# Decay attention scores from 12-bit parts of q and k in single-pass matmuls, with the modulation folded into the same program

**Profiler page.** How to read it: one execution, slowest core, us unless ns; L and a number is a source line. 1 busy time by engine, 2 the same in 40 slices (tenths; PEclk the granted TensorE clock), 3 DMA queues, 4 the chain that set the end, 5 groups by cost and what they waited for, 6 DMA issues and landing times.

```text
span 3798.0 us, 76821 instructions
## 1 busy us (share of the span) xinstructions
PE 3505.4 (92%) x22284; PEld 1580.5 (42%) x22284; DVE 2880.3 (76%) x5857; ACT 2720.7 (72%) x4962; POOL 1429.4 (38%) x1236
## 2 busy tenths in 40 slices
PE   3898988989649999999999999999999999999997
PEld 2555555555424333333333333333333333333333
DVE  3656566566337888888788888878888888888884
ACT  1655555555416888888788888878888888888886
POOL 2333333333233333345433334543343444333432
PEclk9999999999857999999899999999999999999999
DMA  1000000000134443443334444443433444434331
GB/s 29 9 17 10 17 12 14 17 10 16 32 49 60 61 68 60 62 73 66 68 61 68 60 62 73 69 69 60 66 61 61 73 74 68 65 60 64 60 61 35
DMA packets 165189, 191.85 MB, mean 51 GB/s; under 512 B 34672, under 2 KB 89200, under 8 KB 164736
## 3 DMA queue, kind: packets, MB, share of 16 engines
q1 hardware_dynamic: 150784, 184.45, 29.6%
q10 hardware_dynamic: 13952, 1.87, 0.3%
HBM read 23.66 MB, written 8.44 MB: 8 GB/s over the span
## 4 chain that ended last, share of the span: by engine, by line
PE 60%; DVE 4%; ACT 3%; issue 3%; POOL 1%; DMA 0%; ACTq 0%; DVEq 0%; SPq 0%; POOLq 0%
PE b_ps L1473 23%; PE b_ps L1502 18%; PE b_ps L1455 5%; PE b_ps L1546 3%; DVE b_mx L1258 3%; PE b_ps L1554 2%; PE b_ps L1540 2%; PE b_ps L1526 2%; PE b_ps L1533 2%; ACT b_nrows L1394 1%; ACT b_prob L1362 1%; PE b_ps L1510 1%; PE b_ps L1487 1%; ACT b_xi L1341 1%; DVE b_nm L1266 0%
## 5 line engine op out<-in xcount | busy, mean ns | idle before, releaser
L1258 DVE TENSOR_REDUCE b_mx<-b_ps 128x1 f32<-128x512 f32 x3072 | 1956.3, 684 | 341.2 <-PE b_ps L1473 316.2
L1362 ACT ACTIVATE b_prob<-b_ps 128x512 f32<-128x512 f32 x3072 | 1661.5, 595 | 310.4 <-PE b_ps L1487 300.9
L1473 PE MATMUL b_ps<-b_kst,b_qst 48*128 48x512 f32 x3072 | 1152.4, 455 | 39.8 <-DVE b_mx L1258 25.7
L1487 PE MATMUL b_ps<-b_qst,b_kst 50*128 50x512 f32 x3072 | 1150.5, 451 | 2.6 <-ACT b_prob L1362 2.6
L1473 PEld LDWEIGHTS b_ps<-b_kst,b_qst 48*128 48x128 f32 x3072 | 474.0, 188 | 910.6 <-DVE b_mx L1258 722.9
L1502 PE MATMUL b_ps<-b_prob,b_vaug 128*32 128x512 f32 x6144 | 829.3, 612 | 0.0
L1169 POOL TENSOR_TENSOR b_qp<-b_qf,b_splitter 128x512 f32<-128x512 f32 x96 | 100.0, 1041 | 1079.8 <-ACT b_qf L1378 1079.8
L1487 PEld LDWEIGHTS b_ps<-b_qst,b_kst 50*128 50x128 f32 x3072 | 476.5, 186 | 20.3 <-ACT b_prob L1362 14.3
L555 DVE TENSOR_TENSOR a_hidden<-a_ps,a_dec 128x512 f32<-128x512 f32 x256 | 174.8, 690 | 237.1 <-PE a_ps L753 136.1
L633 ACT ACTIVATE a_absd<-a_ps 128x512 f32<-128x512 f32 x256 | 152.5, 596 | 225.4 <-PE a_ps L742 203.7
L1502 PEld LDWEIGHTS b_ps<-b_prob,b_vaug 128*32 128x32 f32 x6144 | 121.3, 108 | 270.9 <-issue 178.8
(11 more groups left out here) (215 smaller groups left out, 4748.1 us busy)
## 6 DMA issues: line engine op xcount, KB each, us to landing
b_kst<-b_kp SPq DMA_DIRECT2D x576, 128.0 KB, 4.4
b_qst<-b_qp SPq DMA_DIRECT2D x576, 128.0 KB, 4.3
a_x<-in_x SPq DMA_DIRECT2D x16, 256.0 KB, 3.0
x_mid<-a_xn SPq DMA_DIRECT2D x16, 256.0 KB, 2.3
b_xi<-x_mid SPq DMA_DIRECT2D x16, 256.0 KB, 2.8
b_xo<-x_mid SPq DMA_DIRECT2D x16, 256.0 KB, 2.7
out<-b_hx SPq DMA_DIRECT2D x16, 256.0 KB, 2.3
a_modb<-mod_rows SPq DMA_DIRECT2D x16, 192.0 KB, 3.4
```

What stands on the lines that cost most here:

```text
L1258: ve.tensor_reduce(mx[s % 2][:, k // CH, k % CH:k % CH + 1], s1_bank[(PAIRS * s + k) % SRING], AX.X, ALU.max).then_inc(max_done.sem, 1)
L1362: ac.activation(prob[n % PRING][:, k % 4, :], s2_bank[(PAIRS * s + k) % SRING], ACT.Exp).then_inc(exp_done.sem, 1)
L1473: pe.matmul(s1_bank[(PAIRS * s + k) % SRING], qst[s % RING][rows, h % 4, c * P:(c + 1) * P].bitcast(FP32R), kst[s % RING][rows, h % 4, :]. ...
L1487: pe.matmul(s2_bank[(PAIRS * s + k) % SRING], kst[s % RING][rows, j, c * P:(c + 1) * P].bitcast(FP32R), qst[s % RING][rows, j, :].bitcast( ...
```

**Timings so far.**

| | before |
|---|---|
| median of three runs | 3802.77 us (3788.79 to 3803.64) |
| profiled execution, its own time | 3799.78 us |
| profiled execution, span | 3798.0 us |
| TensorE busy in the span | 3505.4 us (92%) |
| VectorE, ScalarE, GpSimd busy | 76%, 72%, 38% |
| window 400 to 500 us (decay attention): TensorE, VectorE, ScalarE, GpSimd busy | 86.99, 64.47, 57.35, 37.60 us |
| same window: granted TensorE clock, share of the DMA engines | 0.97, 0.03 |

**Computes.**

```python
mod = (_silu(L0_c) @ L0_wmod).reshape(L0_c.shape[0], 6, 1, -1)
sa, ca, ga, sb, cb, gb = (mod[:, 0], ..., mod[:, 5])
h = _layernorm(x, axis=-1) * (1 + ca) + sa
x = x + ga * _L0_attn_ref(h, ...)
h = _layernorm(x, axis=-1) * (1 + cb) + sb
x = x + gb * _L0_ffn_ref(h, ...)

# inside _L0_attn_ref: H = 16 heads, K = 8 features each
phi_q = jax.nn.elu(q) + 1.0
phi_k = jax.nn.elu(k) + 1.0
lam = jax.nn.sigmoid(x_n @ dec_w + dec_b)
# out_i = sum_j prod_{t in (min(i,j), max(i,j)]} lam_t * (phi_q_i . phi_k_j) v_j
out = _lion(phi_q, phi_k, v_ext, lam)
num, den = (out[..., :K], jnp.maximum(out[..., K:], EPS))
x = residual + ((num / den) @ o_w + o_b)
return x + (gelu(_ln(x) @ f1_w + f1_b) @ f2_w + f2_b)
```

**Change tried.** GpSimd still makes `phiq` and `phik`. VectorE now splits each into a high part (the word with its low 12 bits cleared) and the rest, instead of making four masked copies of each. SyncE transfers copy the parts into `qst` and `kst`, so that 48 rows hold high·high, high·low and low·high for two heads, block-diagonal in `qst`. The scores of a unit become two single-pass (FP32R) matmuls with 48 rows and 256 columns. A unit now covers two heads and two chunks of queries; `diff` has two selecting and two subtracting matmuls of 256 columns instead of four of 128 and one of 512; `intra` runs for pairs of units. The buffers `qp`, `kp`, `qst`, `kst` exist once for both sequences in flight. Features are laid out in another order, the weights being reordered once at the start. The modulation runs on the engines' queues of the decay attention instead of in a block of its own, and some constants are awaited later. `STARTS` is new and `HALF` is 41.465 instead of 39.045.

```diff
-HALF = 39.045
+HALF = 41.465
...
-def modulation_phase(nc, a, mod_rows):
...
-        qm = two("qm", [P, LR, T])
-        km3 = two("km", [P, LR - 1, T])
...
+        qp, kp = sb("qp", [P, 2, T]), sb("kp", [P, 2, T])
+        qst, kst = sb("qst", [P, LR, 2, T]), sb("kst", [P, LR, T])
...
         @block.sync
         def _(sync):
+            sync.dma_start(cT, a["c"].rearrange("b d -> d b"), allow_slow_non_contiguous=True).then_inc(mod_loaded, 16)
+            sync.dma_start(wmod, a["wmod"]).then_inc(mod_loaded, 16)
...
+            sync.wait_ge(mod_steps, 11)
+            sync.dma_start(mod_rows, mod.rearrange("b k n -> b (k n)")).then_inc(mod_stored, 16)
+            sync.wait_ge(mod_stored, 16)
...
+            def scores_of_previous(it, p):
+                prior = (it, 0) if p else (it - 1, 1)
+                sync.wait_ge(M.sem[1 - p], M.at(f"scores{LR * CH - 1}", *prior))
+                sync.sem_inc(stacks_free, 1)
+
+            def s_stackq(it, p):
+                scores_of_previous(it, p)
+                sync.wait_ge(V.sem[p], V.at("qlow", it, p))
+                for g in range(2):
+                    for m in range(2):
+                        for i, part in enumerate(Q_PART):
+                            row = 64 * g + 2 * LK * i + LK * m
+                            sync.dma_start(qst[row:row + LK, :, m, :], qp[64 * g + 32 * m:64 * g + 32 * m + 32, part, :]).then_inc(q_stacked, 16)
+
+            def s_stackk(it, p):
+                scores_of_previous(it, p)
+                sync.wait_ge(V.sem[p], V.at("klow", it, p))
+                for g in range(2):
+                    for i, part in enumerate(K_PART):
+                        row = 64 * g + 2 * LK * i
+                        sync.dma_start(kst[row:row + 2 * LK], kp[64 * g:64 * g + 64, part, :]).then_inc(k_stacked, 16)
...
-            def mask_queries(it, p, m):
-                ve.wait_ge(G.sem[p], G.at("phiq", it, p))
-                ve.tensor_scalar(qm[p][:, m, :], phiq[p][:], placemask[:, m:m + 1], None, ALU.mult).then_inc(V.sig(p, f"maskq{m}"), 1)
...
+            def split(it, p, n, whole, parts, stacked, copies):
+                ve.wait_ge(G.sem[p], G.at(f"phi{n}", it, p))
+                ve.wait_ge(stacked, it * (2 * copies) + p * copies + 16)
+                ve.tensor_scalar(parts[:, 0, :].bitcast(INT32), whole[p][:].bitcast(INT32), -4096, None, ALU.bitwise_and).then_inc(V.sig(p, f"{n}high"), 1)
+                ve.wait_ge(V.sem[p], V.at(f"{n}high", it, p))
+                ve.tensor_tensor(parts[:, 1, :], whole[p][:], parts[:, 0, :], ALU.subtract).then_inc(V.sig(p, f"{n}low"), 1)
...
             def diff(it, p, i):
...
-                for m in blocks:
-                    pe.matmul(bank(p, 3)[:, m * P:(m + 1) * P], pick[:, LR * r + m, :], cum3[p][:, cs], start=(m == 0), stop=False, skip_group_check=True)
-                pe.matmul(bank(p, 3), cum3[p][:, cs], unpick[:, LR * r:LR * r + LR, :].rearrange("k m t -> k (m t)"),
-                          start=False, stop=True, skip_group_check=True).then_inc(M.sig(p, f"diff{i}"), 1)
+                out = bank(p, 3).rearrange("p (c m t) -> p c m t", c=2, m=2)
+                for m in range(2):
+                    pe.matmul(out[:, :, m, :], pick[:, LR * (2 * g + m) + r, :], cum3[p][:, both].rearrange("k (c t) -> k c t", c=2),
+                              start=(m == 0), stop=False, skip_group_check=True)
+                for c, cs in enumerate(chunks):
+                    ins = pe.matmul(out[:, c], cum3[p][:, cs], unpick[:].rearrange("k (m r) t -> k r m t", r=LR)[:, r, 2 * g:2 * g + 2],
+                                    start=False, stop=True, skip_group_check=True)
...
             def scores(it, p, i):
...
+                if i == 0:
+                    pe.wait_ge(q_stacked, it * (2 * Q_COPIES) + (p + 1) * Q_COPIES + 16)
+                    pe.wait_ge(k_stacked, it * (2 * K_COPIES) + (p + 1) * K_COPIES + 16)
...
-                pe.wait_ge(V.sem[p], V.at(f"maskk{r}", it, p))
-                pe.matmul(bank(p, i % 2).rearrange("p (m t) -> p m t", m=LR), km[p][r][:, cs], qm[p][:, :, cs], start=True, stop=True).then_inc(M.sig(p, f"scores{i}"), 1)
+                rows_in = slice(64 * g, 64 * g + 2 * LK * PARTS)
+                for c, cs in enumerate(chunks):
+                    ins = pe.matmul(bank(p, i % 2)[:, 2 * P * c:2 * P * c + 2 * P].rearrange("p (m t) -> p m t", m=2),
+                                    kst[rows_in, r, cs].bitcast(FP32R), qst[rows_in, r, :, cs].bitcast(FP32R), start=True, stop=True)
+                ins.then_inc(M.sig(p, f"scores{i}"), 1)
```

More of the change, by code:

```diff
@@ L8 @@
 FP32R = mybir.dt.float32r
+INT32 = mybir.dt.int32
 ALU = mybir.AluOpType
@@ L226, in decay_attention_phase @@
         qf, qb = two("qf", [P, T]), two("qb", [P, T])
-        qm = two("qm", [P, LR, T])
-        km3 = two("km", [P, LR - 1, T])
-        km = [[km3[p][:, 0, :], km3[p][:, 1, :], km3[p][:, 2, :], llrep[p][:].rearrange("p c h k -> p (c h k)")] for p in range(2)]
+        qp, kp = sb("qp", [P, 2, T]), sb("kp", [P, 2, T])
+        qst, kst = sb("qst", [P, LR, 2, T]), sb("kst", [P, LR, T])
         absd, dec = two("absd", [P, 2, T]), two("dec", [P, 2, T])
         at = hidden
-        un = two("un", [P, T])
+        un = [kf[p][:].rearrange("p c h k -> p (c h k)") for p in range(2)]
         rden = two("rden", [P, CH, LH // 2, 1])
-        attn, attnT = two("attn", [P, CH, 2, LH // 2, LK]), two("attnT", [P, T])
+        attn, attnT = [kb[p][:].rearrange("p c (s h) k -> p c s h k", s=2) for p in range(2)], xnT
         ps = ctx.enter_context(nc.psum_tensor("a_ps", [P, 8, T], FP32))
@@ L238, in bank @@
             return ps[:, 4 * p + n, :]
+        scratch = hidden[1][:].rearrange("p m t -> p (m t)")
+        wmod, mod = scratch[:, 0:6 * D], scratch[0:B, 6 * D:12 * D].rearrange("b (k n) -> b k n", k=6)
+        cT, ex, one_ex, silu = (scratch[:, 12 * D + B * i:12 * D + B * (i + 1)] for i in range(4))
+        sign, size = (hidden[0][0:B, 1 + i, 0:2 * D].rearrange("b (k n) -> b k n", k=2) for i in range(2))
+        given = hidden[0][:, 0, :]
+        given_q, given_k, given_dec, given_decb = given[:, 0:D], given[:, D:2 * D], given[:, 2 * D:2 * D + LH], given[:, 2 * D + LH:2 * D + 2 * LH]
+        gates = mod[:, 2::3, :]
+        mod_loaded, mod_exp, mod_steps, mod_summed, mod_stored = (ctx.enter_context(nc.semaphore("a_" + n)) for n in
+                                                                  ("mod_loaded", "mod_exp", "mod_steps", "mod_summed", "mod_stored"))
         def chunked(ap):
@@ L246, in decay_attention_phase @@
         x_loaded, x_stored = sems("x_loaded"), sems("x_stored")
-        units, rounds, blocks = range(LR * CH), range(2), range(LR)
+        stacks_free = ctx.enter_context(nc.semaphore("a_stacks_free"))
+        q_stacked, k_stacked = (ctx.enter_context(nc.semaphore(f"a_{n}_stacked")) for n in "qk")
+        units, pairs, rounds, blocks = range(LR * CH), range(LR * CH // 2), range(2), range(LR)
         def place(head):
@@ L267, in decay_attention_phase @@
             + [("ll", ["ll", "ll3", "llrep"]), ("cum", ["ct1", "ct2", "ct3", "ct4"]), ("kfb", ["kf", "kb"])]
-            + [(f"mask{n}{m}", [f"mask{n}{m}"]) for n in "qk" for m in blocks] + [(f"at{i}", [f"at{i}"]) for i in units]
+            + [(f"split{n}", [f"{n}high", f"{n}low"]) for n in "qk"] + [(f"at{i}", [f"at{i}"]) for i in units]
             + [(f"attn{r}", [f"floor{r}", f"inv{r}", f"attn{r}"]) for r in rounds]
@@ L283, in decay_attention_phase @@
             + [(f"diff{i}", [f"diff{i}"]) for i in units] + [(f"sc{i}", [f"scores{i}"]) for i in units]
-            + [(f"intra{i}", [f"intra{i}"]) for i in units]
+            + [(f"intra{k}", [f"intra{k}"]) for k in pairs]
             + [(f"{n}{r}", [f"{n}{r}"]) for n in ("inter", "turn") for r in rounds] + [(f"f1_{m}", [f"f1_{m}"]) for m in range(FC)]))
@@ L288, in last @@
             return max(events, key=lambda event: steps.place[event])
-        N_CONST = 16 * (3 + 7 + 2 + 8 + 6 + 12 + 1 + 1)
+        N_CONST = 16 * (3 + 6 + LR + 4 + 2 * LR + 8 + 1)
+        N_LATE = 16 * (2 + 8 + 1)
+        Q_COPIES, K_COPIES = 16 * 4 * PARTS, 16 * 2 * PARTS
         block = ctx.enter_context(nc.Block())
@@ L315, in at_step, with column_loads, value_loads @@
             return go
-        def vector_loads(eng):
-            for i, n in enumerate(("ln1_w", "ln1_b", "ln2_w", "ln2_b", "q_b", "k_b")):
+        def column_loads(eng):
+            for i, n in enumerate(("ln1_w", "ln1_b", "ln2_w", "ln2_b")):
                 eng.dma_start(cols[:, i:i + 1], a[n].rearrange("(p a) -> p a", a=1)).then_inc(ld_const, 16)
+            for i, n in ((4, "q_b"), (5, "k_b")):
+                for m in blocks:
+                    eng.dma_start(cols[32 * m:32 * m + 32, i:i + 1], a[n].rearrange("(r m d a) -> m d r a", r=LR, m=LR, a=1)[m], allow_slow_non_contiguous=True).then_inc(ld_const, 16)
+        def value_loads(eng):
             for half in rounds:
@@ L322, in vector_loads @@
```

(125 more changed lines are left out.)

26 lines of the change are left out of this document (10 added, 16 removed), and 34 rows, old and new, of the table STARTS.

**After the run.** The kernel now needs 3.7% more time.

The changed kernel takes 3941.32 us (median of four runs, 3918.05 to 3974.16) against 3803.2 us. The ratio is 1.0372, 95% interval 1.0275 to 1.0468. The profiled execution took 3922.31 us with a span of 3920.5 us: 122.5 us more than before.

The account below looks back on a forecast made before the run. TensorE's matmul time in the decay attention's units was taken to set the pace. Scores 155 less transfers 50 plus start 12 gave about 117 us off; with unsized gains or losses besides, 3675 us was taken, range 3605 to 3760.

Parts of the forecast that it names:

- I charge 3 us a sequence: Decay attention, TensorE waiting in order for the 18 stack transfers: 3 us a sequence, about 50 us lost.
- 8 us from split to scores: Decay attention, stack transfers: one 128 KB landing of 4.3 us plus twelve small q issues in a row, estimated 8 us.
- The order places other work there: Decay attention, between split and first scores: the neighbour's second half and first differences fill part of the estimated 8 us.
- strongest way to the other side: Decay attention: single stack buffers and transfer latency tie both sequences, some 13 us wait each, about 3840 us; slower given 0.07.
- The gain of the scores: Decay attention, TensorE: a unit's scores fall from 1.07 to 0.38–0.55 us, 133 to 177 us off over 256 units.
- A term put at nothing: Decay attention, TensorE outside the scores: new `diff` and `intra` stream the same columns, counted as nothing; clock not mentioned.
- The start: Kernel start, first constant-dependent work at 40.52 us: no separate modulation block and fewer awaited loads give about 12 us back.
- VectorE isn't the limit: VectorE: loses eight masks of about 0.5 us a sequence, gains four passes of like size, so does not limit.
- what may be won or lost besides: Whole kernel: some more lost to ScalarE and VectorE nearing the limit, or won where the wait is hidden; no size.
- The likeliest case: Whole kernel: cheaper scores outweigh transfer waits, 3675 us; faster given 0.87.

**Why the prediction was wrong.**

Main cause: TensorE waits 8 to 10 us in nearly every sequence for q's stack to arrive, 144.8 us in all, with nothing else left to issue. With the stacking left out after the first sequence and everything else kept, the kernel took 3807.1 us instead of 3941.3 (109 us less between the profiled executions), level with the 3803 before. That nothing was won even then is, as the traces read, the clock: at a granted share of 0.85 instead of 0.98 TensorE's other matmuls took back 8.0 of the 10.4 us a sequence that the scores had saved.

- **The step that failed: "I charge 3 us a sequence" for the transfers, about 50 us.** TensorE's wait was 9 us a sequence, 144.8 in all. The estimate of 8 us from split to scores was taken from one transfer's landing and a queue of twelve. In the trace it is 19.4 us from k's second part (603.03) to the first scores (622.48): six issues for k run first (3.83 us), q's twelve take 8.6 us, and the last data land 6.8 us after the last issue. With each transfer cut to 16 of 512 columns the issues took the same 8.6 us and waits of 2.6 to 4.9 us stayed, at 3892.9 us: bytes and number both count.
- **"The order places other work there" was true only for 7 us.** The neighbour's last matmuls and the first differences end at 612.4; the wait is what is left. The forecast's strongest way to the other side, some 13 us of waiting for the stacks and 3840 us, named the right wait, but also blamed the stack buffers, which exist once for two sequences. They did not hold it: what the transfers waited for last was the split of k; the last scores of the other sequence had ended 22 to 24 us earlier.
- **The gain of the scores, put at 155 us, was too large.** TensorE's time fell as forecast, from 1.07 to 0.45 us a unit. With the old kernel's scores made single-pass, and only buffers moved for it, 138 us of TensorE's time went and 103 us of the kernel's (3702.4 us). In the changed kernel's layout without stacking, going back to four passes cost 122 us of TensorE and 83 us of the kernel. So a quarter to a third did not come through. Part of that can hide behind the rest of a unit, where the next difference waits for ScalarE's absolute value (in the changed kernel's stretches at full clock a unit takes 1.38 us, of which ScalarE's two passes, 0.60 and 0.63, are 1.23), but the larger part is the clock. With single-pass scores in the old kernel, of 8.6 us a sequence that the scores gave up, 1.5 came back in the other matmuls (clock 0.98 to 0.94) and 1.1 as idle time; going back to four passes without the stacking, 7.3 us more of scores were offset by 2.4 in the other matmuls (0.85 to 0.90) and 1.1 of idle time.
- **A term put at nothing: the clock.** The forecast left the rest of TensorE's work as it was. Its matmuls outside the scores, no larger than before, took 42.2 us a sequence against 35.9, at a granted clock of 0.86 against 0.98: about 100 us in sixteen sequences. Without the stacking they took 43.9 us at 0.85, and with 3.7 us more of idling that is all of the 10.4 us that the scores saved, and a little more. It is also most of what keeps that kernel 105 us above the old one with single-pass scores (37.3 us at 0.94). These are readings of traces, and at a higher clock part of that time might have turned into idle time; filling the wait with useless matmuls, and adding one to each unit, did not bring the clock back, and why it fell is open.
- **The new order, not looked at in the forecast, is not shown to cost anything by itself.** The next sequence's q product now stands behind the old one's output projection, 2.5 us after it instead of 2.1 ahead, but TensorE is busy throughout that stretch in both kernels: the same work in another order. No run moved this step alone, and whether the order brings the pauses and the lower clock is open.
- **The start was about right**: 12 us expected, 9.2 found at the first q product; the first stack then took most of it back (first scores at 81.48 instead of 83.24).
- **"VectorE isn't the limit"** holds for its total, but not for its place: the pass that makes the low part of k, which releases the transfers, took 1.64 us where q's took 0.69.
- **The sum itself.** Its terms, 117 us off 3803, give 3686 us, not the 3675 stated; the 11 us between are put down only to what may be won or lost besides, without a figure.

The likeliest case had the right mechanism for the gain and named the transfers as the loss. It failed by pricing a chain of eighteen transfers as one latency, and by taking the clock as given.

**What to carry to other kernels.**

A transfer between two steps of one sequence is priced from the producer's end to the last landing, with every issue ahead of it on the same queue: here 19.4 us for 1.5 MB in eighteen transfers, where one of 128 KB lands in 4.4. Before moving data that way, count what the waiting engine may still issue in that time; here it was 7 us. And test the cheap half of a change alone: single-pass scores in the old layout, with q and k not split in parts, gave -103 us, and the transfers that the split needs cost 134.

The Trainium skill ("DMA: Bandwidth & Descriptors", Rules for kernel authors) says that spreading DMAs over issuing queues saves issue time but adds no bandwidth. When each transfer moved 16 of 512 columns, the waits fell from 8 to 10 us to about 3 to 5 and no further, so both parts matter here, and a second queue could take back only the issue part; no run here tried it.

**What the runs showed of the hardware.**

- The granted clock at 200 to 900 us fell with the change, and neither filling the wait nor a useless matmul in each unit brought it back: 0.97 before, 0.86 changed, 0.81 with the wait filled, 0.80 with transfers of 16 columns, 0.85 without the stacking, and from there 0.89 with a useless matmul in each unit or with four-pass scores; 0.94 in the old layout with single-pass scores. After a pause of 4.4 us, without the stacking, TensorE stayed at half clock (1.2 GHz) from 468 to 478 us although it was busy for all of them. Why the old layout keeps its clock is open.
- VectorE's two split passes are equal in shape and differ in time with what GpSimd does. Sources of the changed kernel, all 16 sequences (duration ns min/median/max):

```profile
L534 DVE TENSOR_TENSOR a_kp<-a_phik,a_kp x16: 1631/1637/1641, 59.2 to 1079.3; 128x512 f32<-128x512 f32 x16
L534 DVE TENSOR_TENSOR a_qp<-a_phiq,a_qp x16: 691/692/693, 62.4 to 1082.5; 128x512 f32<-128x512 f32 x16
```

  k's pass ran at 601.39 us beside a GpSimd product (601.03, 1.44 us) and ended 0.56 us after it; at q's, GpSimd was idle. The Trainium skill ("SBUF — State Buffer", SBUF: two separate sides) says that a VectorE instruction with two SBUF inputs and a GpSimd instruction that reads SBUF lock each other out of a shared port pair; the trace agrees.
- An issue for q cost 0.67 us and more on SyncE's queue whether it moved 512 columns or 16 (twelve in 8.58 and 8.57 us).
